# Expert tiles fed in two early stages, a router pipeline laid out by diagonals, and a first batch normalised tile by tile

## The chip, the core and the metric

The kernel runs on one core of a Trainium2 chip. The metric is the time of one execution on the device in microseconds, the median of several runs. One execution was also recorded by the profiler; times in rows below count from the start of its span.

## What is computed

Four batches of 512 tokens with 256 channels pass through attention (16 heads of 16, causal) and a mixture of 8 experts with two experts for each token. Both parts are modulated by vectors made from `c` and `wmod`.

```python
h = _layernorm(x, axis=-1) * (1 + ca) + sa
x = x + ga * _L0_attn_ref(h, Wq, Wk, Wv, Wo)
h = _layernorm(x, axis=-1) * (1 + cb) + sb
x = x + gb * _L0_ffn_ref(h, gate_w, w1, w3, w2)
...
probs = jax.nn.softmax(router_logits, axis=-1)
topk_vals, topk_idx = jax.lax.top_k(probs, TOP_K)
gate = jax.nn.silu(jnp.einsum('td,edf->etf', x, w1))
up = jnp.einsum('td,edf->etf', x, w3)
expert_out = jnp.einsum('etf,efd->etd', gate * up, w2)
```

## The kernel before

The order of all work is one list, `STEPS`, made by `attention_steps()` (from L109). Each of the five queues (TensorE, VectorE, ScalarE, GpSimd = POOL, and SyncE = SP, which issues most DMAs) walks the same list and does its own share of each step, in that order; semaphores tie them together. So a step that stands earlier in the list stands earlier on every queue that has work in it.

**Head.** SP loads `c`, batch 0, part of `wmod`, the attention weights, the rest of `wmod` and batches 1 to 3. VectorE takes the statistics of the four 128-token tiles of batch 0 (`norm_stats`, L1366 and L1369), POOL turns them to inverse deviations (L768, L769: one addition and one power over four columns), VectorE writes the normalised rows `xn` (`norm_rows`, L1376), TensorE transposes them (`h_cols`, L1029) and ScalarE drains them (L850). TensorE waits for the turned wq and wk (`qk_turned`, L835 on ScalarE) and the other attention weights ahead of the transposes. The projections follow (`project`, L1045), drained by ScalarE (L865) and VectorE (L1392). Ahead of all its steps POOL makes constants, the fills of `v_rows[0]` (L702, L703) and of `k_stack[0]` (L705) last.

**Attention** runs in eight units, s = 0 to 7, two to a batch: row maxima (`max_fill`), scores (`score`, L1098 and L1102 on TensorE, exponentials L894 on ScalarE) and value sums (`value_sum`, L1115). The steps of a unit have times by the table `WHEN`: a number of 0.3 is three tenths into the unit. The "back" of a finished batch is spread between them: for each 128-token tile z_rows, z_cols, out_rows, norm2, h2_cols, router (transposes L1123, L1129, product L1137, transposes L1143, product L1149). `misc2`, two PSUM banks, serves all these small steps in turn, and each waits for the drain of the one two before it. Then a batch is routed: `gate` (L1447, L1448; ScalarE's exponentials L936), four parts of `choose` (L1459 to L1477), `rank` (TensorE L1172 and L1174, VectorE L1485 to L1493), and eight `scatter` steps (POOL, L822) that write the tokens' rows to `routed_dram`. In unit 7 batch 2 is routed, and at 7.35 to 7.4, behind its ranks, stand the counts of batches 0 and 1 and a first table (L1269 to L1262 in the trace).

**Expert tiles.** 39 tiles (TILES) of 128 routed rows, each of one expert, follow. Which expert and which rows is in `table`, filled in stages on VectorE with instructions on one partition: `FIRST` = 8 tiles that hold only rows of batches 0 and 1, known early; `MIDDLE` = 14 and `LAST` = 17 tiles, which need the counts of all batches. A tile has three parts in the list. `tile`: the first product of w1 (L991, eight matmul instructions that the profile shows as x16) and the transposes of the next tile's rows (`turn_rows`, L983). `tile_up`: the product of w3 (L991). `tile_down`: the product of w2 of the tile before (L1001). ScalarE computes the silu (L841) and, at `tile_up` of tile k, copies the weights of tile k+2 (L931, 128x2048). VectorE copies the turned rows (L1310), multiplies (L1316) and scales the result (`y_out`, L1332). POOL gathers the modulation rows (`gather_gb`, L744) and adds the result rows to `sum_dram` or `out` (`store_rows`, L758); each such store waits for the one before. SP loads the rows of tile k four tiles ahead (`AHEAD`, `loads_at`), for tile 8 and more not before tile 6 (`LATE`); `load_rows` waits at tile 8 for the second table, for all scatters of all batches, and for 8 fills of the experts' ends with empty rows (L641, SP).

Batch 3's back and routing have no attention left to stand beside. They are put between the parts of the first tiles, one entry of a list `beside` behind each part. The 24 steps of the back come in threes, eight entries, then route and tables, 13 entries:

```python
back = back_steps(range(b * TT, (b + 1) * TT))
route = [[("gate", b)], [("choose", b, 0)], [("choose", b, 1)], [("choose", b, 2)], [("choose", b, 3), ("rank", b)],
         scatters(b)[:TT], [("counts", 1)], scatters(b)[TT:] + [("fill",)]]
...
beside = [back[n:n + 3] for n in range(0, len(back), 3)] + route
```

Ahead of tile 0, VectorE waits for all expert weights, the first table and all scores (`st_filled`), copies the weights of tile 0 (`first_weights`, L1321 reads the table, L1322 copies), waits for all value sums and copies the turned rows of tile 0.

## Time and profile before

| | us |
|---|---|
| median of 3 runs | 526.94 (526.87 to 527.79) |
| the profiled execution, its own time | 528.28 |
| its span | 526.5 |
| TensorE busy in the span | 480.3 (91%) |
| VectorE, ScalarE, POOL busy | 280.8, 255.1, 219.0 |

The page of the profile gives busy time by engine, the span in 40 slices, the chain that ended last, and groups of instructions. In a row of the timeline stand start, duration, engine, line, operation, output<-input, count, and in brackets how long the engine was idle before it and what ended that. Granted clock 1.00 is 2.4 GHz of TensorE, 0.50 is 1.2 GHz.

### The profile page before, as it was taken

The page shows a single profiled execution, that of the slowest core. Times are in us where ns is not written, and L with a number is a line of the kernel's source. Part 1 is how long each engine was busy: PE and PEld are TensorE (multiplying, and loading weights), DVE is VectorE, ACT ScalarE, POOL GpSimd, SP SyncE. Part 2 cuts the span into 40 slices and gives each one's busy share as a digit, 9 for nine tenths or more (in the row PEclk, how much of TensorE's full clock was granted, in tenths as well). Part 3 has the DMA queues.
Part 4 walks back from the last instruction along what each step waited for, and adds up shares of the span by engine and source line. Part 5 has one row for each costly group of instructions (what it writes and reads, how often), then busy time and mean ns, then how long its engine had stood idle before and what let it go on. Part 6 is the DMA issues. An engine that isn't in the chain of part 4 may idle for free.

```text
span 526.5 us, 9998 instructions
## 1 busy us (share of the span) xinstructions
PE 480.3 (91%) x3410; PEld 352.3 (67%) x3410; DVE 280.8 (53%) x795; ACT 255.1 (48%) x417; POOL 219.0 (42%) x240
## 2 busy tenths in 40 slices
PE   6988899999998989899778988699999999999994
PEld 4343534465544655355438878699999999999993
DVE  3676678668887677778344536623222222222221
ACT  3332556754684546755772463235444454444420
POOL 7150211213520664164363726553544542555432
PEclk8887999999999989899996999999999999999999
DMA  8690428633340624359592223654444446554422
GB/s 281 188 246 8 121 62 251 199 102 80 107 121 3 203 73 134 80 184 373 192 339 60 62 42 93 150 90 72 73 74 77 65 78 190 87 90 79 68 34 30
DMA packets 40548, 63.98 MB, mean 122 GB/s; under 512 B 4647, under 2 KB 31471, under 8 KB 38931
## 3 DMA queue, kind: packets, MB, share of 16 engines
q1 hardware_dynamic: 31475, 48.87, 31.1%
q0 software_dynamic: 9024, 14.47, 15.6%
q8 instruction: 28, 0.46, 0.4%
q14 instruction: 21, 0.17, 0.1%
HBM read 44.05 MB, written 21.38 MB: 124 GB/s over the span
## 4 chain that ended last, share of the span: by engine, by line
PE 67%; DVE 12%; DMA 9%; issue 4%; ACT 3%; SPq 3%; POOL 1%; DVEq 0%; ACTq 0%; POOLq 0%
PE mx L991 26%; PE st L1001 12%; PE misc L1045 5%; PE mx L1066 5%; PE pv L1115 4%; DVE mx L1405 3%; PE st L1098 3%; DMA arena<-w 2%; DMA arena<-split_dram 2%; PE misc L1137 2%; PE misc L1037 2%; PE st L983 2%; DMA split_dram<-arena 2%; DVE row_max L1409 2%; DMA arena<-wk 1%
## 5 line engine op out<-in xcount | busy, mean ns | idle before, releaser
L991 PE MATMUL mx<-arena 128*128 128x128 f32 x1248 | 156.2, 280 | 1.0 <-DVE arena L1310 1.0
L991 PEld LDWEIGHTS mx<-arena 128*128 128x128 f32 x1248 | 152.4, 196 | 3.2 <-DVE arena L1310 1.3
L894 ACT ACTIVATE arena<-st 128x512 f32<-128x512 f32 (+1 forms) x176 | 92.4, 555 | 52.0 <-PE st L1102 50.8
L931 ACT ACTIVATE arena<-arena 128x2048 f32 x37 | 70.7, 1912 | 65.1 <-PE mx L991 61.5
L1405 DVE CUSTOM_DVE_ANT_0 mx<-mx,max_mask 128x384 f32<-128x384 f32 (+1 forms) x128 | 78.3, 636 | 12.2 <-PE mx L1066 11.8
L1066 PE MATMUL mx<-arena 96*128 96x128 bf16 (+3 forms) x256 | 66.0, 314 | 12.1 <-DVE row_max L1405 5.4
L1001 PE MATMUL st<-arena 128*128 x312 | 74.0, 380 | 1.3 <-DVE arena L1332 0.9
L1098 PE MATMUL st<-arena 99*128 99x512 bf16 (+3 forms) x256 | 62.8, 305 | 0.5 <-ACT arena L894 0.3
L1001 PEld LDWEIGHTS st<-arena 128*128 128x128 f32 x312 | 56.3, 190 | 7.8 <-issue 1.7
L758 POOL DMA_INDIRECT sum_dram<-arena x22 | 35.0, 1589 | 52.2 <-DVE arena L1332 47.9
L1316 DVE TENSOR_TENSOR arena<-arena,mx 128x512 f32<-128x512 f32 x39 | 26.8, 688 | 55.5 <-PE mx L991 55.5
L1066 PEld LDWEIGHTS mx<-arena 96*128 96x128 bf16 x256 | 22.6, 101 | 49.0 <-DVE row_max L1405 20.7
L841 ACT ACTIVATE arena<-mx 128x512 f32<-128x512 f32 x39 | 23.3, 597 | 64.6 <-PE mx L991 64.6
L1115 PE MATMUL pv<-arena 128*32 128x128 f32 (+3 forms) x512 | 47.2, 450 | 0.1
L758 POOL DMA_INDIRECT out<-arena x17 | 26.8, 1575 | 47.7 <-DVE arena L1332 24.5
L744 POOL DMA_INDIRECT arena<-gb_dram,arena x39 | 39.5, 1012 | 15.8 <-issue 11.7
L1310 DVE COPY arena<-st 128x256 f32<-128x256 f32 x39 | 16.5, 424 | 53.2 <-PE st L983 53.2
L774 POOL TENSOR_TENSOR arena<-arena 128x512 bf16<-128x512 f32 x15 | 17.3, 1157 | 63.1 <-ACT arena L870 63.1
L1102 PE MATMUL st<-identb,causal 128*128 128x128 bf16 (+2 forms) x176 | 43.5, 247 | 0.0
L1332 DVE SCALAR_TENSOR_TENSOR arena<-st,arena 128x256 f32<-128x256 f32 x39 | 18.9, 484 | 44.0 <-PE st L1001 41.8
L822 POOL DMA_INDIRECT routed_dram<-h2x,pos_i x32 | 31.8, 994 | 24.1 <-DVE pos_i L1493 15.8
L1409 DVE TENSOR_REDUCE row_max<-mx 128x2 f32<-128x512 f32 (+1 forms) x48 | 32.1, 686 | 12.1 <-PE mx L1071 11.9
(189 smaller groups left out, 582.0 us busy)
## 6 DMA issues: line engine op xcount, KB each, us to landing
arena<-w SPq DMA_DIRECT2D x24, 512.0 KB, 8.2
arena<-split_dram SPq DMA_DIRECT2D x16, 384.0 KB, 5.4
split_dram<-arena SPq DMA_DIRECT2D x14, 384.0 KB, 2.5
arena<-routed_dram SPq DMA_DIRECT2D x39, 129.5 KB, 2.1
arena<-split_dram SPq DMA_DIRECT2D x16, 256.0 KB, 5.2
arena<-split_dram SPq DMA_DIRECT2D x16, 128.0 KB, 5.6
arena<-x SPq DMA_DIRECT2D x3, 512.0 KB, 8.3
arena<-wmod SPq DMA_DIRECT2D x3, 512.0 KB, 6.4
```

The lines of the kernel that those rows point to most:

```text
L744: pool.indirect_dma_start(out=gb_rows[k % GB_RING], out_offset=None, in_=gb_dram[:, :], in_offset=bass.IndirectOffsetOnAxis(ap=xg[k % XG_R ...
L758: pool.indirect_dma_start(out=sum_dram[:, :] if k < DIRECT else out.rearrange("b t d -> (b t) d"), out_offset=bass.IndirectOffsetOnAxis(ap ...
L894: act.activation(probs[k][:, h0:h0 + nh, :], src, ACT.Exp).then_inc(exp_done, 1)
L931: act.activation(up_w[k % 2].rearrange("p c j f -> p (c j f)"), arena[:, bass.ds(e * WCOLS, W2)], ACT.Copy).then_inc(up_w_ready, 1)
L991: ins = pe.matmul(bank[:, i * P:(i + 1) * P], up_w[k % 2][:, which, j, i * P:(i + 1) * P], xg_cols[k % 2][:, j, :], start=(i == 0 and j == ...
L1001: ins = pe.matmul(st[0][:, 0:D], hidden[k % 2][:, j, :], w, start=(j == 0), stop=(j == FK - 1))
L1066: ins = pe.matmul(bank[:, a * w:(a + 1) * w], qs[0:KS, h0 + a, i * P:(i + 1) * P], ks[0:KS, h0 + a, 0:w], start=(a == 0), stop=(nh == 1), ...
L1098: pe.matmul(st[s % ST][:, a * w:(a + 1) * w], ks[0:KB, h, k * P:(k + 1) * P], qs[0:KB, h, k * P:T], start=(a == 0), stop=False, skip_group ...
L1102: pe.matmul(diag, causal[:, :], identb[:, :].unsqueeze(1).to_broadcast([P, nh, P]), start=False, stop=True, skip_group_check=True).then_in ...
L1115: ins = pe.matmul(pv[32 * a:32 * a + 32, k * P:T], v_rows[b % 2][:, k, h, :], probs[k][:, a, :], start=(k == 0), stop=(k == TT - 1), skip_ ...
L1405: dve.tensor_tensor_reduce(mx[f % 2][:, 0:w], mx[f % 2][:, 0:w], max_mask[:, T - w:T], op0=ALU.add, op1=ALU.max, scale=1.0, scalar=NEG, ac ...
L1409: dve.tensor_reduce(row_max[:, u % 2, i, h0:h0 + nh], mx[f % 2][:, 0:nh * w].rearrange("p (h s) -> p h s", h=nh), AX_X, ALU.max).then_inc( ...
```

## The change

Three things, in the list and on the queues.

1. **Head.** Batch 0 comes in two loads of two tiles each, ahead of `c`. VectorE interleaves statistics and aggregation; POOL makes the inverse deviation of each tile alone (8 small instructions for 2), VectorE and TensorE wait tile by tile. The fills of `v_rows[0]` and `k_stack[0]` move behind `xn_ready` on POOL. TensorE waits for `qk_turned` at the projections and for the other weights at `values`, and two of ten filler matmuls (L944) go.
2. **Two stages of first tiles.** `EARLIEST` = 8 tiles of batches 0 and 1 and `MORE` = 4 of batches 0 to 2 make `FIRST` = 12; `LAST` is 13. The first table moves from 7.35 to 7.021, behind batch 2's gate and ahead of its choice. At 7.35 to 7.4 stands a table for the four more tiles. Tile 12 is the first to wait for batch 3. `LATE` goes: all rows are loaded four tiles ahead.
3. **Back by diagonals.** `back_steps` returns one list per diagonal (step n of token tile 0 with step n-1 of tile 1 and so on), and each diagonal is one entry of `beside`: ten entries of 1, 2, 3, 4, 3, 3, 3, 2, 2, 1 steps. The choice comes in two entries, `rank` in one of its own, and all eight scatters with the counts in one.

```diff
-FIRST, LAST = 8, 17
+EARLIEST, MORE, LAST = 8, 4, 13
+FIRST = EARLIEST + MORE
...
-LATE = 2
...
-    "first_tiles": (1.35, 1.4),
+    "first_tiles": (1.021, 1.022),
+    "more_tiles": (1.35, 1.4),
...
-    return [(kinds[n - j], t) for n in range(len(tiles) - 1 + len(kinds)) for j, t in enumerate(tiles)
-            if 0 <= n - j < len(kinds) and kinds[n - j]]
+    return [[(kinds[n - j], t) for j, t in enumerate(tiles) if 0 <= n - j < len(kinds) and kinds[n - j]]
+            for n in range(len(tiles) - 1 + len(kinds))]
...
+                    spread(s, WHEN["more_tiles"], [("counts", 1), ("table", 1, 0), ("table", 1, 1), ("table", 1, 2)])
...
+    route = [[("gate", b)], [("choose", b, 0), ("choose", b, 1)], [("choose", b, 2), ("choose", b, 3)], [("rank", b)],
+             scatters(b) + [("counts", 2)], [("table", 2, 0), ("fill",)], [("table", 2, 1)], [("table", 2, 2)],
+             [("table", 3, 0)], [("table", 3, 1)]]
+    beside = back_steps(range(b * TT, (b + 1) * TT)) + route
...
-    def at(k):
-        return max(0, k - AHEAD if k < FIRST else max(k - AHEAD, FIRST - LATE))
-
-    return [k for k in range(TILES) if at(k) == tile]
+    return [k for k in range(TILES) if max(0, k - AHEAD) == tile]
...
+            sp.dma_start(xs_of(0)[:, 0:2, :], xv[0][:, 0:2, :]).then_inc(first_rows, 16)
+            sp.dma_start(xs_of(0)[:, 2:TT, :], xv[0][:, 2:TT, :]).then_inc(x_loaded[0], 16)
             sp.dma_start(c_sb[:, :], c).then_inc(small_loaded, 16)
...
+                if k == EARLIEST:
+                    sp.wait_ge(table_ready, 2)
+                    for i in range(TT):
+                        sp.wait_ge(scattered[i], 16 * 2 * (B - 1))
...
-            own(pool.memset(v_rows[0], 0.0))
-            const(pool.memset(v_rows[0][:, :, :, HD:HD + 1], 1.0))
-            made(V0_MADE)
-            pool.memset(k_stack[0][96:128, :, :].bitcast(F32), TWO_ONES).then_inc(ones_made, 1)
-            pool.wait_ge(ones_made, 1)
-
             def early_constants():
                 pool.wait_ge(xn_ready, TT)
+                own(pool.memset(v_rows[0], 0.0))
+                const(pool.memset(v_rows[0][:, :, :, HD:HD + 1], 1.0))
+                made(V0_MADE)
+                pool.memset(k_stack[0][96:128, :, :].bitcast(F32), TWO_ONES).then_inc(ones_made, 1)
+                pool.wait_ge(ones_made, 1)
...
+                        for i in range(TT):
+                            pool.wait_ge(stats_ready, AGGREGATED[i])
+                            own(pool.tensor_scalar(rstd[:, i:i + 1], moments[:, i, 1:2], EPS, None, ALU.add))
+                            pool.tensor_tensor(rstd[:, i:i + 1], rstd[:, i:i + 1], minus_half[:, 0:1],
+                                               ALU.pow).then_inc(rstd_ready, 1)
...
-            keep_busy(10)
+            keep_busy(8)
...
-            pe.wait_ge(attn_w_loaded, 48)
-            pe.wait_ge(qk_turned, 2)
...
-                    pe.wait_ge(xn_ready, TT * (b + 1))
                     for i in range(TT):
+                        pe.wait_ge(xn_ready, TT * b + i + 1)
...
+                    if b == 0:
+                        pe.wait_ge(attn_w_loaded, 48)
...
+                    if u == 0:
+                        pe.wait_ge(qk_turned, w + 1)
...
+                elif (stage, part) == (1, 0):
+                    prefix(ntile[:, :])
+                    share(took_more[:, :], ntile[:, :], MORE)
+                    own(dve.tensor_tensor(took_both[:, :], took[:, :], took_more[:, :], ALU.add))
+                elif (stage, part) == (1, 1):
+                    passed(MORE, took_more[:, :], took[:, :])
+                elif (stage, part) == (1, 2):
+                    entries(EARLIEST, MORE, took[:, :])
```

How the order moves, at three places. VectorE in unit 7, at the gate of batch 2, before (`gate_s`, `gate_t`: gate; `gate_p`, `top_w`: choice):

```order
L1447 TENSOR_REDUCE gate_s<-logits 128x4
L1448 TENSOR_TENSOR gate_t<-logits,gate_s 128x32
L1459 TENSOR_REDUCE gate_s<-gate_exp 128x4
L1460 RECIPROCAL gate_s<-gate_s 128x4
L1461 TENSOR_TENSOR gate_p<-gate_exp,gate_s 128x32
L1465 TENSOR_REDUCE top_w<-gate_p 128x4
```

VectorE at the same place in the changed kernel; L1485 and L1486 are the gate, from `upto` on it is the first table:

```order
L1485 TENSOR_REDUCE gate_s<-logits 128x4
L1486 TENSOR_TENSOR gate_t<-logits,gate_s 128x32
L1284 TENSOR_TENSOR upto<-tile_no 1x64
L1288 COPY count_f<-misc 1x8
L1238 CAST count_i<-count_f 1x8
L1239 TENSOR_SCALAR count_i<-count_i 1x8
L1240 CAST ntile<-count_i 1x8
L1244 TENSOR_TENSOR summed<-upto,ntile 1x64
```

Eighteen instructions of the table now stand between the gate and the choice; they stood behind `pos_i`, the last of the ranks.

TensorE in tiles 0 and 1, before (L991: products of a tile; `misc<-ident,arena` z_rows, `misc<-ident,zn` z_cols, `misc<-wog,zn_cols` out_rows):

```order
L991 MATMUL mx<-arena 128x128 x8
L983 MATMUL st<-ident,arena 128x128 x2
L1123 MATMUL misc<-ident,arena 128x128 x4
L1129 MATMUL misc<-ident,zn 128x128 x2
L1123 MATMUL misc<-ident,arena 128x128 x4
L991 MATMUL mx<-arena 128x128 x8
L1137 MATMUL misc<-wog,zn_cols 128x256 x2
L1129 MATMUL misc<-ident,zn 128x128 x2
L1123 MATMUL misc<-ident,arena 128x128 x4
```

TensorE at the same place in the changed kernel (L1002: products, L1138 z_rows, L1144 z_cols, L1152 out_rows):

```order
L1002 MATMUL mx<-arena 128x128 x8
L994 MATMUL st<-ident,arena 128x128 x2
L1138 MATMUL misc<-ident,arena 128x128 x4
L1002 MATMUL mx<-arena 128x128 x8
L1144 MATMUL misc<-ident,zn 128x128 x2
L1138 MATMUL misc<-ident,arena 128x128 x4
L1152 MATMUL misc<-wog,zn_cols 128x256 x2
L1144 MATMUL misc<-ident,zn 128x128 x2
L1138 MATMUL misc<-ident,arena 128x128 x4
```

The first z_cols now has a product of the tile between itself and its z_rows. The first out_rows follows its z_cols with one z_rows between them, as tile 0 has no third product of a tile before it.

POOL in tiles 4 to 6, before (L758 `store_rows`, L744 `gather_gb`, L822 `scatter`):

```order
L758 DMA sum_dram<-arena 2176x256
L744 DMA arena<-gb_dram,arena 128x256
L822 DMA routed_dram<-h2x,pos_i 17536x259 x4
L758 DMA sum_dram<-arena 2176x256
L744 DMA arena<-gb_dram,arena 128x256
L822 DMA routed_dram<-h2x,pos_i 17536x259 x4
```

POOL there in the changed kernel (L765, L751, L837):

```order
L751 DMA arena<-gb_dram,arena 128x256
L765 DMA sum_dram<-arena 2176x256
L837 DMA routed_dram<-h2x,pos_i 17536x259 x8
L751 DMA arena<-gb_dram,arena 128x256
L765 DMA sum_dram<-arena 2176x256
```

The eight scatters of batch 3 stand in one block behind the store of tile 3, ahead of the gather of tile 7 and the store of tile 4.

## Rows read from the trace of the kernel before

**Rows 1.** The page's costliest groups: the scatters on POOL.

```profile
L822 POOL DMA_INDIRECT routed_dram<-h2x,pos_i x32 | 31.8, 994 | 24.1 <-DVE pos_i L1493 15.8
```

**Rows 2.** Windows: stretch, length, busy by engine, PEclk, DMA share, GB/s.

```profile
273.10:276.40 3.30, 0.45 (x3) 0.24 (x3) 1.78 (x2) 1.88 (x2) 2.33 (x3) 0.86 0.86 219
276.40:285.70 9.30, 8.40 (x38) 8.03 (x39) 3.16 (x6) 0.98 (x2) 4.24 (x4) 0.50 0.40 86
...
335.60:340.40 4.80, 0.08 (x1) 0.00 (x0) 2.03 (x9) 1.21 (x2) 0.94 (x1) 0.99 0.41 73
340.40:343.70 3.30, 3.27 (x16) 3.28 (x17) 0.42 (x1) 0.00 (x0) 2.57 (x2) 0.50 0.60 122
343.70:515.50 171.80, 171.80 (x1307) 165.35 (x1307) 49.39 (x93) 75.88 (x61) 78.62 (x61) 1.00 0.44 82
```

**Rows 3.** Chain that ended last: start, length, what.

```profile
292.75 0.87 PE misc L1137 x4
...
351.45 1.78 PE mx L991 x16
353.46 1.79 PE mx L991 x16
355.24 1.73 PE st L1001 x8
356.97 1.78 PE mx L991 x16
```

**Rows 4.** Timeline of the head.

```profile
7.77 0.24 POOL L768 TENSOR_SCALAR rstd<-moments 128x4 f32<-128x4 f32 x1
...
14.04 4.66 PE L1045 MATMUL misc<-arena 128*128 128x512 f32 x8 [0.17 <-ACT arena L850]
14.54 1.41 DVE L1366 BATCH_NORM_STATS2 stats<-arena 128x6 f32<-128x256 f32 x4 [3.83 <-DMA arena<-x]
...
15.98 0.83 DVE L1369 BATCH_NORM_AGGREGATE moments<-stats 128x2 f32<-128x6 f32 x4
```

**Rows 5.** Timeline and table reads, end of attention and start of tile 0.

```profile
262.22 0.17 PE L1172 MATMUL misc<-chosen,earlier 128*128 128x8 bf16 x1 [0.88 <-DVE before L1477]
...
264.63 0.20 DVE L1269 TENSOR_TENSOR upto<-tile_no 1x64 f32<-1x64 f32 x1
...
268.32 0.28 DVE L1262 TENSOR_SCALAR table<-tab_v 1x8 int32<-1x8 f32 x1
...
271.24 0.38 PE L1102 MATMUL st<-identb,causal 128*128 128x512 bf16 x1
...
L1321 DVEq TENSOR_LOAD <-table x2: 551/593/635, 273.5 to 275.5; - x2
...
274.53 1.45 DVE L1322 COPY arena<-arena 128x2048 f32 x1 [5.93 <-issue]
...
276.36 3.78 PE L991 MATMUL mx<-arena 128*128 128x128 f32 x16 [1.03 <-DVE arena L1310]
```

**Rows 6.** Timeline, tiles 0 to 3.

```profile
288.97 0.57 POOL L797 TENSOR_TENSOR rstd<-rstd,minus_half 128x1 f32<-128x1 f32 x1
...
304.40 1.91 ACT L931 ACTIVATE arena<-arena 128x2048 f32 x1 [1.19 <-PE mx L991]
...
306.79 0.58 PE L1149 MATMUL misc<-gate_sb,h_cols 128*128 128x8 f32 x4 [1.91 <-ACT h_cols L909]
...
313.34 1.89 PE L1001 MATMUL st<-arena 128*128 x8
```

**Rows 7.** Timeline, ranks of batch 3 and the rows of tile 8.

```profile
318.79 0.17 PE L1172 MATMUL misc<-chosen,earlier 128*128 128x8 bf16 x1 [1.55 <-DVE before L1477]
...
340.43 0.69 PE L983 MATMUL st<-ident,arena 128*128 128x128 f32 x2 [4.75 <-DMA arena<-routed_dram]
...
340.91 3.30 PE L991 MATMUL mx<-arena 128*128 128x128 f32 x16
...
344.04 1.89 PE L1001 MATMUL st<-arena 128*128 x8
```

79 lines of the change are left out of this document (46 added, 33 removed).

## The prediction

> **What bounds the kernel now.** First the table of stretches: TensorE, the busiest engine, has holes around the start of the expert tiles (0.45 us busy of 3.3) and ahead of tile 8's rows (0.08 of 4.8), and from 343.7 us on it is full for 171.8 us at full clock [rows 2]. In that full part the chain of waits repeats one pattern: 1.78 us for a tile's first product, 1.79 for its second, 1.73 for its third, and 5.52 us from tile to tile (351.45 to 356.97) [rows 3]. The change leaves 39 tiles and these products alone, so all it can win or lose lies before 343.7 us: the head, the end of attention, and tiles 0 to 7. The first product of tile 0 starts at 276.36 [rows 5], the third product of tile 6 at 344.04 [rows 7]: 67.7 us for seven tiles and a bit.
>
> **Head.** Before, POOL starts the inverse deviations of batch 0 at 7.77 us with no wait ahead of it: it came straight from its own fills, and everything of batch 0 followed from there [rows 4]. The change moves those fills (v_rows[0], k_stack[0]) behind xn_ready, halves the first load and works tile by tile. Each tile then costs POOL about 0.9 us (0.57 us for the power [rows 6], plus its addition and the gaps), four in a row, so the last tile is ready about when all were before; the first three tiles are transposed meanwhile, and TensorE no longer waits for the turned wq and wk ahead of the transposes. The projection, at 14.04 [rows 4], can start some 1.3 us earlier. But VectorE next waits for batch 1's rows until 14.54 and works on them until 16.8 (1.41 + 0.83 us) [rows 4], ahead of the projection's drains, and that is pinned by the load's arrival. The first drain gains 0.9, the second up to 1.9. I take **-1.2 us**; the ends are 0 (all of it hidden behind batch 1's load, and POOL's 3.8 us of fills now ahead of batch 1's power) and -2.0.
>
> **End of attention.** The first table is now written ahead of batch 2's choice instead of behind its ranks. It is 18 small VectorE instructions, 264.63 to 268.60 = 3.97 us [rows 5]. Before, they stood where nobody waited for them. Now `choose` and `chosen_ready` come 3.7 us later (0.3 of it lies beside ScalarE's exponentials of the gate), and TensorE's rank products of batch 2 have not moved: they stood 0.88 us for `chosen_ready` at 262.22 [rows 5], and everything of attention behind them is in order on TensorE. So they stand 4.6 us. A stand of 4.8 us ahead of tile 8's rows took the granted clock from 1.00 to 0.50 (2.4 to 1.2 GHz) for 3.3 us [rows 2]; the steps after it began 0.25 and 1.35 us late against the pattern (340.43 to 340.91 to 344.04 [rows 7], against 0.23 and 1.78 in [rows 3]), 1.6 us in all, which is my price of one fall. The last scores were filled at 271.62 [rows 5]; -1.2 + 3.7 + 1.6 puts them at 275.7. The second new table (some 5 us on VectorE) ends at about 273.7 and is hidden there. Before, tile 0 was held by the last weights (the table read starts at 273.5), and first_weights and the rows' copy took it to 276.36, 2.9 us [rows 5]. Now the scores are later than the weights: 275.7 + 2.9 = 278.6, tile 0 starts **2.2 us later** with the head's gain in it. Ends: 0 later, if the tail keeps its clock and catches up, and 3.5.
>
> **Tiles 0 to 3, the back by diagonals.** The back's TensorE work is unchanged; what changes is that z_rows of a token tile and its z_cols, then out_rows, are one TensorE product apart. I walked the new order by hand: products and pattern of rows 3, 0.87 us for an out_rows [rows 3], 0.2 to 0.5 for the transposes and the router. From tile 0's start, at full clock: first product, turned rows of tile 1 and z_rows 0 until 2.4, second product 4.2, z_cols 0 and z_rows 1 until 4.9, a stand, out_rows 0, z_cols 1 and z_rows 2 from 6.7 to 8.5; tile 1 with out_rows 1, z_cols 2, z_rows 3 until 12.3, second product 14.1, out_rows 2 and z_cols 3, third product 16.9, h2_cols 0 and out_rows 3 until 18.1; tile 2 in the same way with two steps a slot until 25.8; tile 3 with the last router until 28.2 and its second product until 30.0. Stands in it: about 1.8 us at the first out_rows (its z_cols drain is queued on ScalarE behind the 1.91 us copy of up weights, as the router was behind 304.40 for its stand to 306.79 [rows 6]), 0.35 at z_rows of the last tile, 0.15 at a router. The stands before a z_cols go. Before, from 276.36 to the end of tile 3's second product (313.34 [rows 6]) took 37.0 us; 9.3 of them at half clock [rows 2]. That half clock began after TensorE had been busy for 0.45 us of 3.3. Now it stands only some 1.2 us of the time between its last value sums and tile 0, which is nearer to the 1.55 us stand at 318.79 [rows 7], where the clock stayed, than to the 2.85. The walk gives 30.0 us with the clock full, 33.7 if it is half as before. I take full: **-7.0** (ends -8 and -3.3).
>
> The Trainium skill (TensorE: Matmul & The Clock Gate, What's actually happening) says that the gate's watch is free-running and not started by the kernel, so that a stand of a middling length may cost a fall in one run and not in the next. By that the central sum could move by one price per stand from run to run; the trace shows one execution only.
>
> **Tiles 3 to 7.** Ranks of batch 3: after tile 3's second product ends, the gate, ScalarE's table load and exponential, and four parts of choice (two to a slot now) end 8.1 us later, where TensorE arrives at 5.6: it stands 2.6 us instead of 1.55. Between 1.55 us, where the clock stayed up, and the 2.85 and 4.8 us behind which it fell, I count a fall (1.6). Then comes the stand at tile 8: the rows of tile 8 needed the ranks and scatters of batch 3; 340.43 waited 4.75 us for them, and with the fall it held the next products to 344.04 [rows 7]. Now tiles 8 to 11 come from batches 0 to 2, whose scatters are done early, and tile 12's rows are asked for at tile 8 and needed at the end of tile 11. Of the moves on the queues: the eight scatters of batch 3 go as one block on POOL (1.27 us each, 0.99 busy [rows 1], so 10.2 us), ahead of gather_gb(7) and store_rows(4); counted from tile 3's second product they end at 23 us, landed at 27, the eight fills on SP at 21, and tile 8 starts at 27. gather_gb(7) then has 10 us until its use, load 11 waits for store 4 and has 15. Nothing else is late. Before: 313.34 to 344.04 = 30.7; now 25.3 + 1.6 = 26.9: **-3.8** (ends -5.4 if the clock stays up, and -2).
>
> From tile 8 on nothing: the copy of the sums to out goes four tiles later, POOL is held 10 us by it and catches up in about nine tiles, before the last.
>
> **Sum.** +2.2 - 7.0 - 3.8 = -8.6 us. The profiled execution took 528.28 us with a span of 526.5, 1.3 above the median of the runs, 526.94; I apply the difference to the median: **518.3 us**. What a measurement of this kernel can tell from no change is about 0.2%, 1.05 us.
>
> **Rivals.**
> - The clock falls at tile 0 as before. For it: TensorE still stands there, behind a tail that has just been cold. Against: the stand is shorter. -3.3 for -7.0: 522.0 us. Chance 0.25.
> - The tail does not move: TensorE and ScalarE were so far ahead that they catch up. Against: between 262.4 and 273.1 there was no hole to use. Then tile 0 starts at 276.4 less little: 515.5. Chance 0.06.
> - The stand only moves, from tile 8 to tile 12 (the change does not do what it says): scatters, fills and the third table would have to be 20 us later than I count. 6.5 us come back: 524.8. Chance 0.03.
> - The block of scatters starves. They run beside VectorE's table work, which POOL's descriptor writing might have to wait for; were each 2.1 us longer, the block would take 27 us, gather_gb(7) would land at 44 of that count, TensorE's third product would stand for it from 38, 6.4 us and a fall: 526.3, no change. Against: the 32 scatters before have a mean of 994 ns, those beside the first table among them [rows 1]. Chance 0.01. The Trainium skill (SBUF — State Buffer, A bandwidth-pool intuition that's wrong) has a POOL-issued transfer at some 3.1 us beside a VectorE copy instead of 0.62; by that rule this rival is the forecast, and the trace disagrees at 0.99.
> - Slower: the tail goes cold and stays cold. If the clock stays at half from the stand at 262 to tile 0, the 10.7 us of attention behind it take up to twice as long, +9 instead of +1.6, tile 0 and 1 are cold too (+3.7), and the ranks' stand adds its own: -8.6 + 7.4 + 3.7 = +2.5, 529.4 us. It decides once the second stretch after the stand is still at half; nothing in the profile has a full TensorE at half for 10 us (9.3 with stands in it at most [rows 2]). Chance 0.03.
>
> **Numbers.** Forecast 0.62 at 518.3. Range 514.4 (head -2.0, no fall in the tail or at the ranks) to 523.6 (cold tile 0, head 0, ends of the back); it leaves out the last three rivals and the corners. Faster 0.96 (all cases but the last two), same 0.01, slower 0.03.
>
> **What would show it.** TensorE's rank products of batch 2 stand 4 to 5 us for VectorE, and the clock falls behind them; first_weights waits for the scores, not for the weights; tile 0 starts near 278.6 at full clock; no stand ahead of a z_cols but one of 1 to 2 us ahead of the first out_rows; a stand of some 2.6 us at the ranks of batch 3; no wait for rows at tile 8 or 12; 39 tiles at 5.52 us from there. Wrong would be: a stand at gather or store, rows of tile 12 late, or a tail of attention that ends no later than before.

## The result, and the profile after

The changed kernel took 524.24 us (median of 10 runs, 520.18 to 526.11) beside 527.37 us of the kernel before on the same chip (10 runs): ratio 0.992, 95% interval 0.9891 to 0.995. Repeated later with more runs it took 525.05 us (12 runs) beside 527.42 (17 runs), ratio 0.9992, interval 0.9945 to 1.0039. The ratios leave out every execution over 1.5% above the fastest of its kernel, and one kernel's executions lie up to 12.5 us apart here (before: 519.67 to 532.44), so means over all runs are given beside them: before 526.27 us (72 runs), changed 524.20 (22 runs), 2.1 us less, plus or minus 1.1 (95%, as all such intervals here). But 35 of those 72 ran on another occasion, when the changed kernel did not run, and they have a mean of 525.06 us, 2.3 plus or minus 1.2 below the other 37 of the same kernel (527.41). Beside the 27 runs of its own two occasions (527.42) the changed kernel is **3.2 us faster, plus or minus 1.4**: 3.7 on the first, 2.9 on the second. The forecast was 8.6 less, 518.3 us, with a range of 514.4 to 523.6: the sign was right, and both medians lie above the range. The 1.05 us that the forecast took for what can be told from no change was too little for a kernel that varies so much.

The profiled execution took 522.39 us, span 520.7, TensorE busy 474.3 us (91%). I cut both timelines at the same five events. "Stand" means a stretch in which TensorE waits at one place, "fall" that its granted clock goes from 2.4 to 1.2 GHz; a tile 0 at half clock is called cold, one at full clock warm.

| stretch | forecast of the difference | before | changed | difference |
|---|---|---|---|---|
| start to the first row-maximum product | -1.2 | 31.04 | 31.32 | +0.3 |
| to TensorE's arrival at batch 2's ranks | 0 | 230.30 | 227.54 | -2.8 |
| to tile 0's first product | +3.4 | 15.02 | 19.13 | +4.1 |
| to the end of tile 3's second product | -7.0 | 36.98 | 32.37 | -4.6 |
| to tile 6's third product | -3.8 | 30.70 | 27.70 | -3.0 |
| to the end | 0 | 182.46 | 182.64 | +0.2 |

The +3.4 is the forecast's +2.2 without the head's -1.2. The second line is not the change's: its steps are the same in both kernels, and over fourteen profiled executions of thirteen kernels it was 226.4 to 231 us whatever was changed, as stretches at half clock came and went in it (in the kernel with fillers counted to its first filler there). The other five give -3.0 us, near the 3.2 of the runs; all six lines give the spans' 5.8.

The first line moves too between executions of one kernel: a second profile of the changed kernel has its first row-maximum product at 29.89 us, not 31.32.

Windows of the changed kernel (stretch, length, busy by engine, PEclk, DMA share, GB/s):

```profile
258.90:263.40 4.50, 0.03 (x2) 0.06 (x2) 3.68 (x21) 0.67 (x2) 0.00 (x0) 0.91 1.06 385
263.40:275.30 11.90, 11.81 (x93) 4.85 (x97) 5.84 (x34) 7.30 (x15) 6.99 (x8) 0.75 0.84 284
...
278.00:284.90 6.90, 5.14 (x44) 4.93 (x45) 3.52 (x7) 3.41 (x4) 4.43 (x4) 1.00 0.32 58
284.90:292.20 7.30, 6.70 (x35) 5.93 (x35) 3.05 (x9) 1.29 (x3) 2.31 (x4) 0.77 0.08 19
...
316.00:318.70 2.70, 0.04 (x1) 0.00 (x0) 2.36 (x13) 1.92 (x2) 0.00 (x1) 1.00 0.40 79
318.70:324.00 5.30, 4.71 (x25) 3.98 (x26) 3.49 (x19) 0.00 (x0) 0.64 (x1) 0.68 0.09 25
324.00:338.10 14.10, 14.10 (x113) 13.69 (x113) 10.73 (x45) 5.61 (x5) 11.05 (x11) 1.00 0.79 176
```

TensorE is idle for 4.5 us, for 1.76 in the third window and for 2.7 in the fifth, and behind each its clock falls: 0.75 is the mean of 11.9 us of which 6 or so stand at half, 0.77 and 0.68 hold some 3.4 us at half each. From 324.0 us on TensorE runs the pattern of [rows 3]: the 4.75 us that it waited for tile 8's rows [rows 7] are gone, and no wait for rows takes their place at tile 12.

Timeline of its TensorE, the waits in question and the products behind them:

```profile
263.37 0.17 PE L1187 MATMUL misc<-chosen,earlier 128*128 128x8 bf16 x1 [4.51 <-DVE before L1515]
...
277.99 2.05 PE L1002 MATMUL mx<-arena 128*128 128x128 f32 x16 [0.96 <-DVE arena L1333]
...
284.90 1.10 PE L1152 MATMUL misc<-wog,zn_cols 128*128 128x256 f32 x4 [1.76 <-ACT zn_cols L920]
...
286.52 1.11 PE L1138 MATMUL misc<-ident,arena 128*128 128x128 f32 x4 [0.30 <-DVE xs_late L1467]
287.43 3.13 PE L1002 MATMUL mx<-arena 128*128 128x128 f32 x16
...
318.73 0.17 PE L1187 MATMUL misc<-chosen,earlier 128*128 128x8 bf16 x1 [2.70 <-DVE before L1515]
...
319.64 2.85 PE L1012 MATMUL st<-arena 128*128 x8 [0.56 <-DVE arena L1339]
```

In the first row VectorE's last step of the choice ends the stand that was 0.88 us in [rows 5]: the table ahead of the choice is all of the difference. Tile 0 starts with a product of 2.05 us instead of 3.78 [rows 5]: its clock is full, as forecast. Then the first out_rows stands 1.76 us for ScalarE's drain, and behind it 3.13 us for sixteen matmuls that take 1.95 in this view elsewhere: the clock fell. The ranks of batch 3 stand 2.70 us, and the third product of a tile behind them takes 2.85 instead of 1.89 [rows 7].

Timeline of its head:

```profile
5.90 0.37 PE L963 MATMUL misc<-ident,c_sb 4*128 4x4 f32 x2 [5.90 <-DMA c_sb<-c]
...
7.28 0.74 DVE L1392 BATCH_NORM_STATS2 stats<-arena 128x6 f32<-128x256 f32 x2
...
14.31 3.67 PE L1060 MATMUL misc<-arena 128*128 128x512 f32 x8 [0.82 <-ACT arena L865]
...
15.74 1.41 DVE L1402 BATCH_NORM_STATS2 stats<-arena 128x6 f32<-128x256 f32 x4 [3.36 <-DMA arena<-x]
```

`c` now stands behind batch 0 on SP and lands at 5.90 us. VectorE has the small steps on `c` ahead of the statistics, so these start at 7.28, and the projection starts at 14.31, not earlier than in [rows 4]. This profile has `c` later than the others: in the five more that load batch 0 ahead of it, it lands at 4.30 to 4.62 us, and the statistics start at 5.67 to 6.00, still behind the 4.68 of before.

### The profile page after: what moved, and what is told of

Its sections match the earlier page's. It is cut to its first block, busy times and chain, and to the rows that moved or that the text cites. A ratio compares the mean times of both kernels' runs of the same rounds, so it can differ in the third digit from the quotient of the medians.

```text
span 520.7 us, 10031 instructions
## 1 busy us (share of the span) xinstructions
PE 474.3 (91%) x3409; PEld 347.8 (67%) x3409; DVE 283.9 (55%) x819; ACT 255.6 (49%) x417; POOL 221.3 (43%) x246
## 3 DMA queue, kind: packets, MB, share of 16 engines
q1 hardware_dynamic: 31491, 48.87, 31.3%
## 4 chain that ended last, share of the span: by engine, by line
PE 69%; DVE 14%; DMA 4%; issue 4%; POOL 4%; ACT 3%; SPq 1%; DVEq 0%; ACTq 0%; POOLq 0%
PE mx L1002 27%; PE st L1012 12%; PE pv L1130 5%; PE misc L1060 5%; PE mx L1081 5%; PE st L1113 4%; DVE mx L1443 3%; PE misc L1152 2%; PE misc L1050 2%; DMA split_dram<-arena 2%; PE st L994 2%; DVE row_max L1447 1%; PE st L1117 1%; PE misc L1164 1%; PE misc L1138 1%
## 5 line engine op out<-in xcount | busy, mean ns | idle before, releaser
L1002 PE MATMUL mx<-arena 128*128 128x128 f32 x1248 | 154.1, 277 | 1.0 <-DVE arena L1333 1.0
L1002 PEld LDWEIGHTS mx<-arena 128*128 128x128 f32 x1248 | 150.3, 194 | 3.3 <-DVE arena L1333 1.2
L944 ACT ACTIVATE arena<-arena 128x2048 f32 x37 | 70.7, 1912 | 53.6 <-PE mx L1002 53.6
L1081 PE MATMUL mx<-arena 96*128 96x128 bf16 (+3 forms) x256 | 64.9, 308 | 12.8 <-DVE row_max L1443 5.5
L765 POOL DMA_INDIRECT sum_dram<-arena x26 | 41.3, 1589 | 61.6 <-DVE arena L1355 52.7
L1113 PE MATMUL st<-arena 99*128 99x512 bf16 (+3 forms) x256 | 64.0, 310 | 0.4 <-ACT arena L909 0.3
L751 POOL DMA_INDIRECT arena<-gb_dram,arena x39 | 39.5, 1012 | 12.8 <-issue 11.4
L837 POOL DMA_INDIRECT routed_dram<-h2x,pos_i x32 | 31.8, 993 | 25.7 <-DVE pos_i L1531 17.2
L1113 PEld LDWEIGHTS st<-arena 99*128 99x128 bf16 x256 | 24.0, 102 | 22.3 <-ACT arena L909 9.2
L1447 DVE TENSOR_REDUCE row_max<-mx 128x2 f32<-128x512 f32 (+1 forms) x48 | 32.1, 686 | 12.3 <-PE mx L1086 12.0
```

The costliest lines, as they stand in the source:

```text
L751: pool.indirect_dma_start(out=gb_rows[k % GB_RING], out_offset=None, in_=gb_dram[:, :], in_offset=bass.IndirectOffsetOnAxis(ap=xg[k % XG_R ...
L765: pool.indirect_dma_start(out=sum_dram[:, :] if k < DIRECT else out.rearrange("b t d -> (b t) d"), out_offset=bass.IndirectOffsetOnAxis(ap ...
L944: act.activation(up_w[k % 2].rearrange("p c j f -> p (c j f)"), arena[:, bass.ds(e * WCOLS, W2)], ACT.Copy).then_inc(up_w_ready, 1)
L1002: ins = pe.matmul(bank[:, i * P:(i + 1) * P], up_w[k % 2][:, which, j, i * P:(i + 1) * P], xg_cols[k % 2][:, j, :], start=(i == 0 and j == ...
L1081: ins = pe.matmul(bank[:, a * w:(a + 1) * w], qs[0:KS, h0 + a, i * P:(i + 1) * P], ks[0:KS, h0 + a, 0:w], start=(a == 0), stop=(nh == 1), ...
L1113: pe.matmul(st[s % ST][:, a * w:(a + 1) * w], ks[0:KB, h, k * P:(k + 1) * P], qs[0:KB, h, k * P:T], start=(a == 0), stop=False, skip_group ...
```

## The experiments

Times are medians; the ratio is to the kernel before on the same chip and occasion. The fillers of the fifth are products whose results nobody reads. "Over all runs" compares means with the changed kernel's 22 runs. The first four kernels ran on the occasion on which the kernel before was 2.3 us faster with no edit, so their differences to the changed kernel can hold as much that is not their edit's. Beside before of their own occasion (35 runs) they are 4.2 plus or minus 1.9, 1.0 plus or minus 1.2, 1.6 plus or minus 1.6 and 1.9 plus or minus 1.6 us faster, in this order, where the changed kernel is 3.2 plus or minus 1.4.

### The first table behind the ranks again

```diff
-    "first_tiles": (1.021, 1.022),
+    "first_tiles": (1.345, 1.349),
```

> The changed kernel with its first table put back behind batch 2's ranks (first_tiles at 1.345 of the unit, ahead of more_tiles); nothing else. Theory: the stand of TensorE at the ranks of batch 2 (4.51 us in the changed kernel, 0.88 before) is that table's 18 instructions, and it is the largest part of what the forecast missed at the end of attention. Then the stand is under 1.5 us, from TensorE's arrival at those ranks to tile 0 it is 15 to 16 us instead of 19.1, no fall of the clock stands in the tail, and the kernel is some 4 us faster than the changed one: ratio to before about 0.984. Rival: both tables behind the ranks keep VectorE busy for 9 us and hold up first_weights, so tile 0 starts as late as now: stand gone, 18 to 19 us to tile 0, ratio 0.992.

Measured: 521.21 us (12 runs), ratio 0.9898 (0.9852 to 0.9944); over all runs 3.4 plus or minus 1.9 us below the changed kernel, and 2.7 plus or minus 1.8 below the three others of its occasion, all of which keep the early table. The stand at batch 2's ranks is 0.88 us again, and from TensorE's arrival there to tile 0 it takes 15.94 us instead of 19.13. But the clock was half at tile 0:

```profile
275.12 3.78 PE L1002 MATMUL mx<-arena 128*128 128x128 f32 x16 [1.61 <-DVE arena L1333]
...
284.53 1.10 PE L1152 MATMUL misc<-wog,zn_cols 128*128 128x256 f32 x4 [1.76 <-ACT zn_cols L920]
...
286.64 1.95 PE L1002 MATMUL mx<-arena 128*128 128x128 f32 x16
```

From tile 0 to the first out_rows it takes 9.41 us instead of the changed kernel's 6.91: the cold tile 0 costs 2.5. The stand at the first out_rows is the same 1.76 us, but here no fall follows it, and the product behind takes 1.95 us instead of 3.13. From the out_rows to tile 1's second product it takes 6.15 us against 7.75, so that fall costs 1.6 us. Tile 0 to tile 3's second product takes 33.27 us in all.

### The old head in the changed kernel

```diff
...
-            sp.dma_start(xs_of(0)[:, 0:2, :], xv[0][:, 0:2, :]).then_inc(first_rows, 16)
-            sp.dma_start(xs_of(0)[:, 2:TT, :], xv[0][:, 2:TT, :]).then_inc(x_loaded[0], 16)
             sp.dma_start(c_sb[:, :], c).then_inc(small_loaded, 16)
+            sp.dma_start(xs_of(0), xv[0]).then_inc(x_loaded[0], 16)
...
```

and with it the statistics, deviations, fills and waits of before.

> The changed kernel with the whole head of before (one load of batch 0 behind c, statistics and inverse deviations over four tiles, fills ahead, old waits). Theory: the new head gains nothing: c lands 3.5 us later behind the rows (5.90 instead of 2.39), VectorE works on c first, so the first max_fill product starts at 31.3 instead of 31.0. Then this kernel starts it at 31.0 and its ratio to before is that of the changed one, 0.992, within noise. Rival: the 2.8 us that the changed kernel is shorter between the first max_fill product and the ranks of batch 2 come from the new head in some way (other order of landings); then this kernel is 2 to 3 us slower than the changed one, ratio 0.997.

Measured: 524.54 us, ratio 1.0 (0.9967 to 1.0033); over all runs -0.2 plus or minus 1.3 us against the changed kernel. The first row-maximum product comes at 31.34 us (31.32 in the changed kernel, 31.04 before). The ratio itself missed the theory's 0.992 and is nearer to the rival's 0.997, and beside before of its own occasion this kernel gains 2.2 plus or minus 1.9 us less than the changed one does. What speaks against the rival is that the next two kernels, which keep the new head, come out as low on this occasion: they are 0.5 plus or minus 1.6 and 0.9 plus or minus 1.6 us faster than this one. So no gain of the new head is seen, and one of up to some 2 us is not excluded by this experiment alone.

### `c` ahead of batch 0

```diff
+            sp.dma_start(c_sb[:, :], c).then_inc(small_loaded, 16)
             sp.dma_start(xs_of(0)[:, 0:2, :], xv[0][:, 0:2, :]).then_inc(first_rows, 16)
...
-            sp.dma_start(c_sb[:, :], c).then_inc(small_loaded, 16)
```

> The changed kernel with the load of c ahead of the two loads of batch 0, as before; nothing else. Theory: c lands at about 2.4 us, its conversion is out of VectorE's way, statistics start at 4 to 4.7, the normalised rows of the last tile are done at 9 to 9.5 instead of 12.2, and the projection starts about 12.5 to 13 instead of 14.3. Batch 1's load pins the drains, so 1 us or so is left at the first max_fill product (30.3 to 30.8). Ratio 0.990. Rival: wq and wk landing and ScalarE's turning of them (to 11.9) hold the drains of the transposes anyway: projection at 13.8 or later, nothing gained.

Measured: 524.04 us, ratio 0.9994 (0.9954 to 1.0034); -0.7 plus or minus 1.7 against the changed kernel, not told apart. In the timeline `c` lands at 2.30 us and the statistics start at 4.09, so 3.2 us of the head's delay go. But VectorE then waits for batch 1:

```profile
15.61 1.41 DVE L1402 BATCH_NORM_STATS2 stats<-arena 128x6 f32<-128x256 f32 x4 [3.26 <-DMA arena<-x]
...
17.80 0.66 DVE L1430 SCALAR_TENSOR_TENSOR arena<-misc,arena 128x512 f32<-128x512 f32 x1
```

The first drain of a projection, behind these statistics and their aggregation, starts at 17.80; the same row of before stood at 17.66. The first row-maximum product is at 30.68. Over the fourteen profiles it comes at 30.0 to 31.3 us with the old head (five, mean 30.9), at 29.9 to 31.9 with the new one (six, mean 31.0), and at 30.6 to 31.1 with the new one and `c` first (three, mean 30.8).

### The back in threes again

```diff
-    beside = back_steps(range(b * TT, (b + 1) * TT)) + route
+    back = sum(back_steps(range(b * TT, (b + 1) * TT)), [])
+    beside = [back[n:n + 3] for n in range(0, len(back), 3)] + route
```

> The changed kernel with the back of batch 3 in flat entries of three steps as before, the new route behind it; nothing else. Theory: the diagonals are worth what the stretch from tile 0 to the end of tile 3's second product lost, 37.0 to 32.4 us, less what the clock at tile 0 gave: a stand of about 0.9 ahead of the first z_cols comes back, the one of 1.76 ahead of the first out_rows goes, the one behind ScalarE's weight copy in tile 2 (1.9) comes back. Stretch 33 to 34.5 us if the clock stays full, ratio 0.994 to 0.996. Rival: the diagonals give nothing by themselves and the 4.6 us were the clock's alone: stretch 32 to 32.5, ratio 0.992.

Measured: 523.89 us, ratio 0.9981 (0.9942 to 1.002); -1.0 plus or minus 1.7 against the changed kernel. From tile 0 to tile 3's second product 34.67 us (32.37 by diagonals), from there to tile 6's third 25.96 (27.70): 60.6 against 60.1. As they stand in the change, the diagonals are worth half a microsecond by these two profiles, and nothing that the runs can tell.

Two stands of this kernel ended in falls: the router's in tile 2 (1.90 us, a third product of 2.51 us behind it) and batch 3's ranks (1.70 us, a product of 3.30 us). The first is the 1.91 us stand of [rows 6], behind which the clock stayed full in the kernel before. The third product behind it, here:

```profile
307.35 2.51 PE L1013 MATMUL st<-arena 128*128 x8 [0.35 <-issue]
```

and in the kernel before:

```profile
307.73 1.99 PE L1001 MATMUL st<-arena 128*128 x8 [0.35 <-issue]
```

### Fillers in the three stands

```diff
+                    if b == 2:
+                        pe.wait_ge(mx_drained, FILLS * UNITS)
+                        keep_busy(16, mx[0])
+                    if b == 3:
+                        keep_busy(9, pv)
                     pe.wait_ge(chosen_ready, b + 1)
...
+                    if t == (B - 1) * TT:
+                        pe.wait_ge(z_copied, 4 * B)
+                        keep_busy(6, pv)
                     wait_evacuated(pe, ("z_cols", t))
```

> The changed kernel with filler matmuls (128x512, into banks that nobody uses there, results unused) on TensorE inside its three long stands: 16 ahead of the ranks of batch 2, 6 ahead of the first out_rows of batch 3, 9 ahead of the ranks of batch 3. No wait is taken away. Theory: the stands cost twice, once as time and once as the half clock behind them; the fillers keep the clock at 1.00 behind all three, so the ranks of batch 2 to tile 0 take 17.0 to 17.8 us instead of 19.1, tile 0 to the end of tile 3's second product 30.6 to 31.2 instead of 32.4, from there to tile 6's third product 26.2 to 26.8 instead of 27.7. Mean span 3 us lower than the changed kernel's, about 519. Rival: the tail behind the ranks is ScalarE's (exponentials) and the clock costs nothing there; only the last two stretches shrink, by 1 us each at most.

Measured: 520.18 us (6 runs), ratio 0.9856 (0.9804 to 0.9908); 4.4 plus or minus 1.6 us below the changed kernel. Timeline of its TensorE:

```profile
261.56 3.62 PE L958 MATMUL mx<-identb 128*128 128x512 bf16 x16
266.14 0.18 PE L1196 MATMUL misc<-chosen,earlier 128*128 128x8 bf16 x1 [0.97 <-DVE before L1524]
...
285.17 1.47 PE L958 MATMUL pv<-identb 128*128 128x512 bf16 x6 [1.72 <-ACT zn_cols L920]
...
318.56 0.18 PE L1196 MATMUL misc<-chosen,earlier 128*128 128x8 bf16 x1 [0.67 <-DVE before L1524]
```

The clock did not fall from 258 us on. Tile 0 starts 16.75 us behind the arrival at the ranks (261.56 to 278.31) instead of 19.13, so the fall in the tail cost 2.4 us; the stretch behind tile 3 takes 25.95 us instead of 27.70, so that fall cost 1.8. The middle fillers missed their stand (they came behind it, since my wait ahead of them ended with it) and made up for little more than themselves: 31.95 us from tile 0 to tile 3's second product instead of 32.37.

### The two stages alone

```diff
-    beside = back_steps(range(b * TT, (b + 1) * TT)) + route
+    back = sum(back_steps(range(b * TT, (b + 1) * TT)), [])
+    beside = [back[n:n + 3] for n in range(0, len(back), 3)] + route
...
-    "first_tiles": (1.021, 1.022),
+    "first_tiles": (1.345, 1.349),
```

with the head of before and the route in the entries of before; what is left of the change is `EARLIEST`, `MORE`, the tables and the loads.

> The kernel before plus the two stages of first tiles alone (12 first tiles, second table beside the first behind batch 2's ranks); head, flat back in threes and the route's entries as before. Theory: the rows of tile 8 are no longer waited for, so the stretch from tile 3's second product to tile 6's third takes 24.2 to 24.8 us instead of 30.7; the 9 us of tables end just as the last weights land, so tile 0 starts 15 to 16 us after TensorE comes to the ranks, as before; tiles 0 to 3 take 34.7 to 37 by the clock. Mean span 5 us below before. Rival: the two tables make tile 0 late by 1 us or more, and what is gained at tile 8 is half lost there.

Measured: 518.62 us (6 runs), ratio 0.9835 (0.9774 to 0.9896); 5.8 plus or minus 2.4 us below the whole change. Beside before of its own occasion it is 9.0 plus or minus 2.6 us faster. From the arrival at the ranks to tile 6's third product it takes 74.7 us (before 82.7, changed 79.2): 14.65 to tile 0, 35.91 to tile 3's second product, 24.18 from there. The stages alone give more than the change: the rest of it took some back. Tile 0 is warm here, and the middle figure holds a fall behind the router's stand:

```profile
299.74 0.90 PE L1154 MATMUL misc<-gate_sb,h_cols 128*128 128x8 f32 x4 [1.90 <-ACT h_cols L916]
300.65 3.78 PE L1006 MATMUL st<-arena 128*128 x8
```

### Three empty entries

```diff
-    route = [[("gate", b)], [("choose", b, 0), ("choose", b, 1)], [("choose", b, 2), ("choose", b, 3)], [("rank", b)],
+    route = [[("gate", b)], [("choose", b, 0), ("choose", b, 1)], [("choose", b, 2), ("choose", b, 3)], [], [], [("rank", b)],
...
-    beside = back_steps(range(b * TT, (b + 1) * TT)) + route
+    back = back_steps(range(b * TT, (b + 1) * TT))
+    beside = back[:2] + [[]] + back[2:] + route
```

So one more product of a tile lies ahead of the first out_rows, and two more ahead of batch 3's ranks; no work is added.

> The changed kernel with three empty entries in the list that stands beside the tiles: one behind the second diagonal (tile 0 has no third product, so the second and third diagonals touched) and two ahead of the ranks of batch 3. Theory: the stand ahead of the first out_rows (1.76) goes, and with it the fall of the clock in tile 1; the stand at the ranks (2.70) goes with its fall. Tile 0 to the end of tile 3's second product 29.0 to 30.0 us instead of 32.4, then 22.5 to 24 instead of 27.7; no wait for rows at tile 12. Mean span about 7 us below the changed kernel's, 515. Rival: every wait moves on with the step: VectorE is behind by its route work whatever TensorE does meanwhile, and the products of the tiles wait for its drains instead; under 3 us.

Measured: 517.38 us (6 runs), ratio 0.9801 (0.9749 to 0.9852); 7.3 plus or minus 1.5 us below the changed kernel. From tile 0 to tile 3's second product 29.77 us instead of 32.37, from there to tile 6's third 22.54 instead of 27.70, and no fall of the clock behind tile 0. The stands of 4.52 at batch 2's ranks and its fall stay.

### The table late, `c` first and the empty entries together

The edits of the first, third and seventh kernel.

> The changed kernel with the first table behind the ranks of batch 2, c loaded first, and the three empty entries of e7. Theory: the parts add: 3 us from the table (15.0 to 16.0 us from the ranks to tile 0), 7 us from the entries (sum of the next two stretches 52 to 54 us instead of 60), 0 to 0.5 from c. Mean span about 511.5 to 513, ratio to before about 0.978 to 0.981. Rival: at tile 0 the clock falls again, since TensorE stands there 2.8 us for the weights as in the kernel before, and takes back 3 to 4 us: 515 to 516.

Measured: 512.92 us (6 runs), ratio 0.972 (0.9669 to 0.9771). Windows from the stand ahead of tile 0 (columns as above):

```profile
274.30:277.50 3.20, 0.42 (x3) 0.22 (x3) 1.63 (x3) 1.63 (x2) 2.48 (x3) 1.00 0.82 248
277.50:307.20 29.70, 28.29 (x216) 26.14 (x216) 13.69 (x35) 12.33 (x23) 19.47 (x25) 1.00 0.32 64
307.20:329.80 22.60, 22.60 (x179) 21.67 (x179) 16.53 (x75) 12.87 (x12) 11.39 (x10) 1.00 0.50 109
```

Tile 0 waits for the last weights again (0.42 us busy of 3.2), yet here its clock stayed full; from 307.2 on there is no hole at all.

### The changed kernel again

No edit.

> The changed kernel itself once more, on the chip and beside the runs of before that the three kernels below share. My theory (the stands ahead of batch 2's ranks, ahead of the first out_rows and ahead of batch 3's ranks, each with a fall of the clock, took back what the stages gave): about 3 to 4 us below before, ratio 0.992 to 0.995, and the stands of 4.5, 1.76 and 2.7 us again in the same places, since VectorE's and ScalarE's queues set them and not chance. If instead the result of the first comparison was an unlucky set of executions, the ratio comes near the forecast's 0.984.

Measured: see the result. The stands are the same to 0.01 us (4.51, 1.76, 2.70), each with its fall; the stretches from the arrival at the ranks on take 19.31, 32.41 and 27.71 us. So they come from the order of the work, not from an unlucky execution. The ratio, 0.9992, was nearer to 1 than either theory had it; over all runs of the occasion the kernel is 2.9 plus or minus 2.1 us below before, as the first theory had it.

### The kernel before with its table early

```diff
-    "first_tiles": (1.35, 1.4),
+    "first_tiles": (1.021, 1.022),
```

> The kernel before with one pair of numbers changed: its first table stands ahead of batch 2's choice. My theory, that this place alone costs the end of attention about 4 us: the stand at batch 2's ranks goes from 0.88 to about 4.5 us, the granted clock falls behind it, tile 0 starts 4 us later (19.1 us behind TensorE's arrival at the ranks instead of 15.0), nothing changes before or behind, and the time rises by some 3 to 4 us (ratio 1.006 to 1.008). Rival, that the early table harms only together with the second new table or the new head: ratio 1.000, since tile 0 is held by the last weights as before and the tail has slack until then.

Measured: 529.35 us (6 runs), ratio 1.0106 (1.0043 to 1.0168); over all runs 2.7 plus or minus 1.4 us above before's 72, and 1.7 plus or minus 2.1 above the 17 of its own occasion, so the cost in time is less sure than the stretch. Timeline:

```profile
266.08 0.17 PE L1172 MATMUL misc<-chosen,earlier 128*128 128x8 bf16 x1 [4.52 <-DVE before L1477]
...
280.65 2.05 PE L991 MATMUL mx<-arena 128*128 128x128 f32 x16 [0.96 <-DVE arena L1310]
...
307.12 0.58 PE L1149 MATMUL misc<-gate_sb,h_cols 128*128 128x8 f32 x4 [1.90 <-ACT h_cols L909]
308.03 1.99 PE L1001 MATMUL st<-arena 128*128 x8 [0.33 <-issue]
```

Tile 0 starts 19.09 us behind the arrival instead of 15.02, as in the changed kernel: the rival falls. One step I had not expected: "nothing changes behind" is wrong. Tile 0 is not held by the weights any more and starts warm, and the same back in threes takes 32.99 us instead of the 36.98 of before; the stretch behind it then took 1.7 us more (32.42 for 30.70), of which 1.4 is a longer stand for tile 8's rows (6.18 for 4.75).

The last two rows are the router's stand again, with no fall. This kernel, the stages alone and the back in threes all start tile 0 warm and take the same 26.47 us from there to the end of this stand; behind the same 1.90 us the clock fell in the other two (1.7 and 2.9 us lost up to tile 3's second product) and stayed full here.

### The fastest with its back in threes

The kernel with everything together, its back as in the fourth, without the empty entry that has no place there.

> The fastest kernel so far (late table, c loaded first, padded slots) with the back in threes again instead of by diagonals; the two empty slots ahead of batch 3's ranks stay, the one ahead of the first out_rows goes. If the diagonals are worth nothing in themselves and the empty slots did it all: the time is the same as with diagonals (about 513, ratio 0.972). If the diagonals are worth what their stands are short of the threes' stands, once no stand of their own is left: the stands of 0.9, 0.3, 0.4, 0.24, 0.17, 1.9 and 0.35 us come back (4.3 against 1.4) and perhaps one fall, so from tile 0 to tile 3's second product 33 to 35 us instead of 29.8, and a time some 3 to 5 us longer (516 to 518, ratio 0.978 to 0.982).

Measured: 516.79 us (6 runs), ratio 0.9884 (0.9816 to 0.9953); over all runs 4.3 us above the one by diagonals (517.00 and 512.74; intervals of 1.5 each). From tile 0 to tile 3's second product 36.90 us instead of 29.76, with a cold tile 0 and its 3.78 us product again. Against the 32.99 of the same back at full clock (the kernel before this one), the diagonals with their empty entry are worth 3.2 us. The other 3.9 are the clock's: 2.4 of the cold tile 0, and 1.5 of a fall behind the router's 1.90 us stand.

### The fastest with the old head

The edit of the second kernel in the kernel with everything together.

> The fastest kernel so far with the head of before. My theory, that the head by tiles gives nothing because VectorE is held for batch 1's rows and because of the loads' order: the first max_fill product at 31.0 us as before, and the same time as with the new head and c first (about 513, ratio 0.972, the two within 0.2 per cent). Rival, that c loaded first restores the forecast's gain of 1.2 us in the head: then this kernel is 1 to 1.5 us slower than that one.

Measured: 511.92 us (6 runs), ratio 0.9772 (0.9681 to 0.9863), over all runs 511.34 against 512.74 with the new head: 1.4 plus or minus 3.1 us below, not told apart. The first row-maximum product is at 30.00 us (31.08), where the theory had 31.0. That the new head with `c` first gains 1 us or more is not borne out.

## Why the prediction was right and wrong

**The bound was read rightly.** From tile 6's third product on, both kernels take 182.5 us to 0.2; all of the change lies ahead of it.

**Head, -1.2 forecast, about 0 measured.** The step that failed is "that is pinned by the load's arrival": the arrival was taken from the timeline of before, and not asked for again with the changed order of loads. Two DMAs ahead of `c` move its landing from 2.39 us to 4.3 to 5.9, and VectorE's statistics stand behind its small steps on `c`. With `c` first that goes, but in the three profiles of that order batch 1's statistics start at 15.4 to 15.8 us instead of 14.54 [rows 4], and the first drain stands behind them at 17.6 to 17.9. The size is less sure than the "0" sounds: the first row-maximum product moves by 1.4 us between two profiles of the changed kernel. The means of 30.9, 31.0 and 30.8 us with the old head, the new one and the new one with `c` first carry it more than any single one.

**End of attention, +3.4 forecast, +4.1 measured.** The stand is shown from both sides: the table early in the kernel before gives +4.07, late in the changed kernel -3.19. The stand was 4.5 us as worked out (4.6). The price of the fall was the mis-sized term: 1.6 forecast, 2.4 by the kernel with fillers, since 6.8 us stood at half clock and not 3.3.

**Tiles 0 to 3, -7.0 forecast, -4.6 measured.** The step that failed is that the 1.8 us stand at the first out_rows was counted for its length alone. It was there (1.76), and a fall behind it cost 1.6 us (7.75 us instead of 6.15 to tile 1's second product), by the first experiment's profile, which has the same stand and no fall. I had weighed a fall for tile 0 and for the ranks, and not for this stand. The other 0.8 of the 2.4 us missed is the walk: with that stand at full clock the stretch would take 30.8 us, not 30.0, and the walk is behind by that much where tile 1's second product starts (13.06 us from tile 0, by the same rows, instead of 12.3). The 29.8 us of the two kernels with an empty entry that were compared are no test of the walk, as they have no such stand.

**What the -7.0 was made of.** More of it was the clock at tile 0 than the diagonals: with the back in threes the stretch takes 32.99 us at full clock and 36.98 in the kernel before. In the fourteen profiles tile 0 was warm in all eight with the table early (it then waits 0.96 us for VectorE behind full TensorE work), and cold in three of the six with it late (before, the first and the eleventh experiment), where it waits for the last weights. A cold tile 0 cost 4.0 us in the kernel before and 2.4 and 2.5 in the two others.

**What decides a fall is left open.** The three cold ones waited 1.87 to 2.00 us and then 1.03 to 1.61, the three warm ones 1.11 to 1.45 and then 0.86 to 1.72, so the first wait may decide it; the sum does not (2.90 us in the kernel before, cold, 3.13 in the kernel with everything, warm). Nor does the length of a stand decide it alone. The 1.76 us stand ended in a fall in four of five profiles, the router's 1.90 or 1.91 in three of five, the ranks' 1.70 in its only one, and 1.55 in none of three. The Trainium skill (TensorE: Matmul & The Clock Gate, What's actually happening) has the gate's watch free-running, so that one kernel comes out otherwise from run to run. The trace agrees as far as different kernels with the same rows can show it: after the same 26.47 us from a warm tile 0, the same 1.90 us stand was followed by a fall in two profiles and by none in a third. So a difference of two single profiles can hold 1.5 to 4.0 us for each such place that an average over executions has only in part.

**Tiles 3 to 7, -3.8 forecast, -3.0 measured.** Right in its steps: a stand of 2.7 us (2.6 forecast) with a fall, no wait at tiles 8 and 12, and the block of eight scatters holds nobody. The stretch took 27.7 us for 26.9: 0.56 us more for VectorE's product behind the ranks, and 1.8 for the fall instead of 1.6.

**The rivals.** The starved scatters, the stand that only moves, the tail that does not move and the tail that stays cold did not come. The scatters of batch 3 took 0.96 to 0.99 us each and came 1.27 us apart, as forecast; they ran beside VectorE instructions of at most 0.69 us, so a scatter beside a long copy was not tried. The cold tile 0 did not come in the changed kernel either; half its price was paid in tile 1. The nearest figure to the result, 524.8 of the stand that only moves, is so by chance: no wait for rows stands at tile 12.

**The range** reached to 523.6 and missed by under 1 us at one median, 1.5 at the other. Four terms fell short on the same side, and I had summed their ends as if they were free of each other, while a fall of the clock behind each stand is one cause in three of them. The last error is the point from which a stand costs the clock: I put it between 1.55 and 2.85 us by two rows (the 2.85 are two waits, of 1.87 and 1.03 us, in the timeline), and asked it of the ranks and of tile 0 only. The 1.91 us stand of [rows 6], with the clock full behind it, lay between the two and was not used; it would have spoken for no fall in tile 1, and the later profiles show that such a stand goes either way. Both prices belonged into the range there.

**What the stages are worth.** Beside before on the same occasion they give 9.0 plus or minus 2.6 us alone. The whole change gives 3.2 plus or minus 1.4, since the early table takes some 4 back and the diagonals without an empty entry put a stand in front of the first out_rows and a longer one at the ranks. With three empty entries, the table behind the ranks and `c` loaded first, the whole is worth 14.6 plus or minus 1.9 us: 512.92 us.

## What to carry to other kernels

A stand of TensorE is to be priced with a possible fall of the clock, 1.6 to 2.4 us here beside its length where it was isolated behind the ranks and the out_rows, and every stand in a forecast needs that asked; where rows on record show it both ways, both prices go into the range. An empty entry in the interleave, which puts one more product of the main work between a step and its use, took away both here and added no work. Work that is made early must not go ahead of the choice that a full engine waits for: ask who waits behind the place, not only who needs the result. And a difference of 4 us between two single profiles may be the clock's: count on how many executions a cold stretch stands before its removal is put down as a gain. The same holds for runs of different occasions: the unchanged kernel differed by 2.3 us between them, so each variant belongs beside runs of its base from the same occasion.

## What the hardware showed that I had not expected

- The kernel before, unchanged, took 519.67 to 532.44 us in 72 executions, and the granted clock over the whole span went from 0.95 to 0.99 with them.
- Stands of 1.70 to 1.91 us at three places (first out_rows, the router in tile 2, batch 3's ranks) ended in a fall to 1.2 GHz in eight of the eleven cases that the profiles hold, and not in the other three, while 4.5 us at the ranks filled with 3.62 us of products that nobody reads kept 2.4 GHz.
- The load of `c` (4 KB), landed at 2.3 to 2.5 us as the first DMA in eight profiles, came at 4.30 to 5.90 us in the six with batch 0's rows (two loads of 256 KB) issued ahead of it, though it was issued only 1.0 us later (1.81 for 0.80).
